# L0 expert stages: TensorE takes the three down passes of a chunk before the gate and up passes

## What was changed

In each step of an L0 group, the three down passes of chunk k - 1 are issued directly behind the spread pass of chunk k + 1, and the six gate and up passes of chunk k + 2 come behind them. Waits stay with their passes. The other engines' programs are not touched.

```diff
                 for k in range(N0):
                     if k + 1 < N0:
                         spread0(m, r, p, k + 1)
+                    if k:
+                        down0(r, p, k - 1)
+                    elif not is_first(g):
+                        down0(r - 1, 1 - p, N0 - 1)
                     if k + 2 < N0 + last:
                         up0(m, r, p, k + 2)
                     if k + 1 == N0 and last:
                         spread0(m, r, p, N0)
-                    if k:
-                        down0(r, p, k - 1)
-                    elif not is_first(g):
-                        down0(r - 1, 1 - p, N0 - 1)
                     if k == 1 and not is_first(g):
                         out_T(s_yT, r)
                     if nxt and k == 3:
```

## The program it belongs to

```python
shared = jax.nn.silu(x @ shared_w_gate.T) * (x @ shared_w_up.T) @ shared_w_down.T
shared = shared * jax.nn.sigmoid(x @ shared_gate_w.T)
...
gu = jnp.einsum('nd,edf->nef', x, w_gate_up)
g, h = jnp.split(gu, 2, axis=-1)
h = jax.nn.silu(g) * h
expert_out = jnp.einsum('nef,efd,ne->nd', h, w_down, combine)
out = expert_out + shared
```

## The kernel as it stood

| what | us |
|---|---|
| median of 3 runs | 1195.64 (1194.77 to 1196.34) |
| the profiled execution | 1193.93, span 1192.1 |
| TensorE busy | 990.9 (83% of the span) |
| VectorE busy | 822.3 (69%) |
| ScalarE busy | 648.8 (54%) |
| GpSimd busy | 645.6 (54%) |

### Its profile

The page is one execution under the profiler, slowest core; times in us unless marked ns, Lnnn a source line. Parts: engine busy times, 40 slices in busy tenths (PEclk is TensorE's granted clock), DMA queues, the critical chain, the costliest instruction groups (busy, mean ns, idle before and its releaser), DMA issues.

```text
span 1192.1 us, 17008 instructions
## 1 busy us (share of the span) xinstructions
PE 990.9 (83%) x4796; PEld 788.7 (66%) x4796; DVE 822.3 (69%) x2552; ACT 648.8 (54%) x1287; POOL 645.6 (54%) x599
## 2 busy tenths in 40 slices
PE   4999999989889999997664799995588864999980
PEld 3888888767668888885453587774356653877760
DVE  6777787756777777775444577774598844777764
ACT  4666655677555565653110476674466701767663
POOL 1666666632346666664677266565126763466661
PEclk9999999999999999998555799998799955999995
DMA  9960000000000000000112676661301116676627
GB/s 330 413 262 1 0 0 0 1 1 1 1 1 1 1 0 0 0 1 0 37 50 98 215 247 230 240 216 61 105 23 36 42 40 213 210 248 233 239 101 223
DMA packets 44918, 122.79 MB, mean 103 GB/s; under 512 B 8240, under 2 KB 21168, under 8 KB 38960
## 3 DMA queue, kind: packets, MB, share of 16 engines
q1 hardware_dynamic: 34864, 101.24, 23.8%
q0 software_dynamic: 9984, 20.73, 5.5%
HBM read 31.25 MB, written 42.27 MB: 62 GB/s over the span
## 4 chain that ended last, share of the span: by engine, by line
PE 49%; POOL 14%; DVE 12%; DMA 10%; issue 8%; ACT 6%; DVEq 0%; POOLq 0%; SPq 0%; ACTq 0%
PE bank L801 11%; PE bank L797 11%; PE bank L798 11%; DMA y_rows<-ysb,to_row 8%; POOL y_rows L515 6%; POOL slot_rows L495 6%; PE bank L805 4%; PE bank L862 3%; DVE lo L1759 2%; PE bank L1048 1%; DVE work L1473 1%; DMA y_pairs<-y_rows 1%; PE bank L818 1%; PE bank L1143 1%; DVE ysb L1728 1%
## 5 line engine op out<-in xcount | busy, mean ns | idle before, releaser
L464 POOL TENSOR_TENSOR lo<-work,hi 128x512 fp32r<-128x512 f32 (+1 forms) x176 | 227.2, 1291 | 171.5 <-ACT hi L597 171.4
L515 POOL DMA_INDIRECT y_rows<-ysb,to_row x184 | 195.0, 1060 | 147.0 <-DVE ysb L1728 95.6
L597 ACT ACTIVATE hi<-work 128x512 fp32r<-128x512 f32 (+1 forms) x176 | 111.0, 631 | 101.1 <-DVE work L1424 100.7
L495 POOL DMA_INDIRECT slot_rows<-row,pos x128 | 124.8, 975 | 60.9 <-issue 34.4
L1414 DVE TENSOR_TENSOR work<-work,bank 128x512 f32<-128x512 f32 (+1 forms) x176 | 120.3, 684 | 53.6 <-ACT work L603 47.2
L797 PE MATMUL bank<-xh,w_high 128*128 128x512 f32 (+1 forms) x352 | 141.4, 402 | 2.3 <-ACT work L603 1.5
L1759 DVE TENSOR_TENSOR lo<-work,hi 128x512 fp32r<-128x512 f32 x184 | 126.9, 692 | 19.3 <-ACT hi L672 16.0
L801 PE MATMUL bank<-xl,w_high 128*128 128x512 f32 (+1 forms) x352 | 139.2, 396 | 0.0
L798 PE MATMUL bank<-xh,w_low 128*128 128x512 f32 (+1 forms) x352 | 139.1, 395 | 0.0
L670 ACT ACTIVATE work<-bank,staged 128x512 f32<-128x512 f32 x184 | 129.7, 705 | 6.7 <-PE bank L801 6.3
L1424 DVE TENSOR_TENSOR work<-work,bank 128x512 f32<-128x512 f32 (+1 forms) x176 | 120.3, 684 | 12.8 <-DVE work L1414 2.1
(11 more groups left out here) (223 smaller groups left out, 2308.2 us busy)
## 6 DMA issues: line engine op xcount, KB each, us to landing
staged<-experts SPq DMA_DIRECT2D x46, 1028.0 KB, 5.0
slot_rows<-row SPq DMA_DIRECT2D x1, 19008.0 KB, 51.2
xg<-slot_rows SPq DMA_DIRECT2D x46, 264.0 KB, 4.1
y_pairs<-y_rows SPq DMA_DIRECT2D x16, 512.0 KB, 5.1
experts_raw<-w_all SPq DMA_DIRECT2D x2, 2048.0 KB, 14.0
y_rows<-ysb,to_row POOLq DMA_INDIRECT x184, 2.7
w_raw<-w_all SPq DMA_DIRECT2D x4, 520.0 KB, 7.6
slot_rows<-row,pos POOLq DMA_INDIRECT x128, 2.3
```

Of the source, the lines that this page charges most:

```text
L464: nc.gpsimd.tensor_tensor(lo[0:M, n, :], work[0:M, 1, n, :], hi[0:M, n, :].bitcast(F32), ALU.subtract).then_inc(s_ul, 1)
L495: nc.gpsimd.indirect_dma_start(to, bass.IndirectOffsetOnAxis(pos[:, q % ROW_RING, j, k:k + 1], 0), row[:, q % ROW_RING, j, :], None).then_ ...
L515: nc.gpsimd.indirect_dma_start(y_rows[:], bass.IndirectOffsetOnAxis(to_row[:, t % 4, b:b + 1], 0), ysb[:, t % 2, b, :], None).then_inc(m_s ...
L597: A(hi[0:M, n, :], work[0:M, 1, n, :], ACT.Copy).then_inc(s_uh, 1)
```

## A guess before measuring

The prediction took TensorE as the bound: waits of 1.57 us per group, about 15 times, give 23.6 us on 1195.6 us, with perhaps 3 us for handing over and 0.7 us per stage end. Forecast 1220 us, range 1210 to 1232 us.

## On the chip

Run time went up by 2.4%.

The kernel with the change takes 1221.97 us (1220.58 to 1226.03, 4 runs) against 1195.2 us before (1193.71 to 1196.34, 4 runs): a ratio of 1.0235, 95% interval 1.0214 to 1.0256. It is slower by 26.8 us, inside the range and near the 1220 us that were predicted.

A forecast was written before the change was run, and what follows sets the result against it.

The forecast's parts named there:

- TensorE sets the pace: L0 expert stages: TensorE is busy for all 30 us from 120 to 150 us, so no reordering can gain time.
- waits of 0.75, 0.38 and 0.44 us at chunks 0, 2 and 8: Down passes called 1.38 us earlier wait for lo in three of eleven chunks: 1.57 us per group, about 23.6 us.
- 3 us for restarts: Handing over after each TensorE wait, estimated at 0.1 us each, may add 3 us to the kernel.
- terms that were named as possible: Additions that may come: 3 us for handing over after waits, and about 0.7 us at each stage's end for later up passes.
- The list of waits: TensorE's down passes in a group: waits for lo at chunks 0, 2 and 8 only, in sum 1.57 us.
- The statement that eight chunks have over 1.4 us in hand: Down passes of a group: in all chunks but 0, 2 and 8, lo is ready over 1.4 us before it is read.
- The end of a stage: At each stage's end, the later up passes may add about 0.7 us.
- The way to the other side: Earlier copy-out frees hi and lo sooner, chains settle a microsecond earlier per group, waits vanish: 1195.6 us; chance of same 0.05.
- The rival that later gate and up passes cost by themselves: Experiments' rival: gate and up, three passes later, delay the silu, products and everything behind; no chance given.

## Review

### Why the prediction was right, and what it missed

**TensorE sets the pace, so a new order could gain nothing.** The forecast read from the trace that TensorE was busy without a break in the L0 expert stages. That holds. The groups of 512 tokens, 11 chunks each, had followed one another every 27.05 us; with the change it is 28.93 us, with the same 4796 matmul instructions, and with each of the five other orders that were run it was between 27.23 and 28.93 us. None gained.

**The main cause: operands that come too late for the earlier place.** The three down passes of a chunk were called 1.38 us earlier. The last of them reads `lo`, the low part of the chunk's product, which GpSimd writes in 1.29 us; in chunks 0, 2 and 8 it is not there yet, and TensorE stands and waits with all passes behind it, though gate and up passes were ready. The late starts make 1.81 of the 1.87 us by which the group that was taken apart became longer. The chains that end in `lo` did not move: `lo` of chunk 0 ends 6.43 us behind the transposes of the routing weights, as before (6.45 us), that of chunk 2 11.84 us behind them in both, and that of chunk 8 10.78 us behind the passes of the routing's logits (10.80 before). With the early place in chunks 0, 2 and 8 alone the kernel took 1222.22 us and the groups 28.93 us, the whole of the loss from three steps of eleven. With the early place in chunks 4 to 7, 9 and 10 alone it took 1199.48 us and 27.23 us a group.

**The size per group was right, partly because two errors cancel.** Forecast were waits of 0.75, 0.38 and 0.44 us at chunks 0, 2 and 8, in all 1.57 us, and 3 us for restarts (the pass behind a late one starts late as well), 0.2 us a group. Measured are 0.77, 0.24 and 0.48 us, 1.49 us, and three restarts of 0.10 or 0.11 us behind them, 0.32 us: 1.81 us against 1.57 + 0.2 = 1.77. The wait at chunk 2 is smaller since the delay of chunk 0 counts with its restart (1.38 - 0.25 - 0.87 = 0.26). The restart was taken as 0.1 us without a row for it; that was its size, but three a group in 15 groups are 4.5 us and not 3. The time of 1220 us also left some of the terms that were named as possible out: 1195.6 + 23.6 + 3 + 1.4 = 1223.6 us, and measured are 1221.97. That forecast and time lie within 2 us has luck in it: other parts of the kernel changed by +2.9 and -4.2 us, and runs of the kernel before lay between 1188.47 and 1199.71 us.

**The list of waits was not complete.** At chunk 0 the first down pass also waits 0.35 us for ScalarE's copy of the group before out of the same bank, which the forecast did not see. It added nothing here, since the wait for `lo` would have filled that time anyway. Where only the passes that read `lo` went back to their old place, it was nearly the whole loss: 0.72 of 0.79 us a group, and 1209.13 us. With the early place in chunks 0, 2 and 8 alone, the copy came later than with the whole change and made 0.72 us of the 0.88 us at chunk 0.

The statement that eight chunks have over 1.4 us in hand was wrong as well. Before, chunk 3 had 1.37 us and chunk 1 had 0.89 us (`lo` ends at 140.28 and is read at 141.17). Chunk 1 was covered only by the delay that chunk 0 had made. Chunk 9 has 1.60 us, but its passes moved past seven passes, 1.61 us; it came up short by 0.09 us when the other waits were away.

**The end of a stage.** That the later up passes cost 0.7 us at a stage's end was right in kind: with the change, the last group of a stage was longer by 1.54 and 0.68 us. The second is the three passes by which gate and up come later; in the two runs with gate and up two passes later it was 0.45 and 0.46 us.

**The way to the other side did not happen.** It was that the earlier down passes let the result be copied out earlier and so settle all chains earlier. The copy did start earlier, 4.97 us behind the transposes of the routing weights instead of 5.23, but `lo` did not wait for it. The chain that ends in `lo` starts at those transposes, whose place is the same: ScalarE, which copies the weights, waits 1.71 us for them, and the silu of chunks 0 and 1 come behind that copy.

**The rival that later gate and up passes cost by themselves falls inside a group.** With the down passes between gate and up, the loss was 0.58 us a group, where the time in hand gave 0.5 to 0.6 and half of the whole loss would be 0.9. With the two passes that read `hi`, the high part, early in ten chunks, and the `lo` passes and all of chunk 0 in the old place, the kernel took 1200.47 us; of the 0.35 us a group that were left, 0.30 are one wait, 0.19 us for `hi` of chunk 2 and its restart, and no other start was late.

What stays open: the 2.9 us in the L0 attention between the stages, where the granted clock was 0.94 instead of 0.98, and the 4.2 us given back behind the second stage; the change does not touch either, and neither was tried by itself. Nor was it taken apart why the end of the first stage lost 1.54 us and not 0.7.

### What to carry to other kernels

Before passes are moved ahead on an engine that is full, set the end of each operand's write beside the start of the pass that reads it, chunk by chunk: what has less in hand than the move becomes a wait of the whole engine, and once a wait stands in the list, it hides the next short chunk. A pass that is ready does not overtake one that waits, so the pass with the latest operand belongs last in the step; here the order with all three down passes last was the fastest of the seven. Count each wait with its restart, and look for all that the moved pass waits on, here also the copy that frees its bank.

### What was not expected of the hardware

After each wait, the next pass started 0.33 or 0.34 us later instead of 0.23, however short the wait: even 0.09 us of waiting (chunk 9, with the early place in six chunks only) cost another 0.11. From the end of `lo` to the start of the pass that reads it there were 0.05 or 0.06 us.

The subtraction of 128x512 that writes `lo` took 1.29 us on GpSimd, and the same subtraction in a later stage of this kernel (L1759) 0.69 us on VectorE. The Trainium skill has VectorE about twice as fast in such work ("GPSIMD Engine Reference", Engine selection); the trace agrees with 1.9. Whether `lo` of chunks 0, 2 and 8 would be ready in time if VectorE wrote it was not tried.
